# A top-1 mixture of eight low-rank experts: weights held in TensorE, 512 tokens streamed in high and low parts, token weights read back from HBM

## What was changed

The stage now works in groups of four tiles (512 tokens) and units of two experts (128 inner rows, four units a group, 32 in all). The weights are stationary and the tokens move, and the inner rows come out on the partitions, so that the intermediate result isn't turned. Operands are split in a high and a low fp32r part, and three products (high-high, high-low, low-high) stand for one f32 product. The token weights, which must now lie along the free axis and be the same for the 64 partitions of an expert, are turned, stored to HBM and loaded back spread over the partitions, by SyncE. The output comes out with features on the partitions and is turned before it is added. The deferred loads are issued after the second group's weight loads. The first ten tiles are turned and routed ahead of the first unit, and each unit then turns tile n + 10.

The diff, cut:

```diff
--- before.py
+++ after.py
...
-    G, W = 2, 256
...
-    token_moe(nc, env, "l0f", G, W, E, load, route1, route_act, route2, gated=False, mult=mult, prep=prep)
+    Q4 = 4
+    TOK = Q4 * P
+    GROUPS = NT // Q4
+    UNITS = E * R // P
+    N = GROUPS * UNITS
+    TURN, LOGIT = 10, 9
+    PARTS = ((0, 0), (0, 1), (1, 0))
+    wd = nc.dram_tensor("l0_token_weights", [E, T], F32).ap()
+
+    with Stage(env, "l0f") as st:
+        wa = [st.sb(f"a{i}", [P, DC, E * R], F32R) for i in range(2)]
+        wb_ = [st.sb(f"b{i}", [P, UNITS, D], F32R) for i in range(2)]
+        wg = [st.sb(f"g{i}", [P, DC, E], F32R) for i in range(2)]
+        iota = st.sb("iota", [P, E])
+
+        with Stage(env, "l0w") as sw:
+            ps_w = [sw.ps(f"ps_w{u}", [P, TOK]) for u in range(4)]
+            turned, high, low, made = (sw.sem(n) for n in ("turned", "high", "low", "made"))
+            down = [w.bn[:, o].rearrange("p e r -> p (e r)") for o in range(DC)]
+            jobs = [([part[:, c, :] for part in wa], [(w.an[:, j, c * P:(c + 1) * P], P) for j in range(UNITS)]) for c in range(DC)]
+            jobs += [([part[:, 2 * h:2 * h + 2, :].rearrange("p j d -> p (j d)") for part in wb_],
+                      [(down[o][:, j * P:(j + 1) * P], P) for j in (2 * h, 2 * h + 1) for o in range(DC)]) for h in range(UNITS // 2)]
+            jobs += [([part[:].rearrange("p c e -> p (c e)") for part in wg], [(w.gn[:, c * P:(c + 1) * P], E) for c in range(DC)])]
...
+                    pe.wait_ge(w.loaded, w.total)
+                    for k, (_, srcs) in enumerate(jobs):
+                        if k >= 4:
+                            pe.wait_ge(low, k - 3)
+                        for m, (src, n) in enumerate(srcs):
+                            ins = nc.tensor.transpose(ps_w[k % 4][:, m * n:(m + 1) * n], src, env.ident[0:n, 0:n])
+                        ins.then_inc(turned, 1)
+
+                @block.scalar
+                def _(act):
+                    for k, ((hi, lo), srcs) in enumerate(jobs):
+                        act.wait_ge(turned, k + 1)
+                        nc.scalar.activation(hi, ps_w[k % 4][:, 0:len(srcs) * srcs[0][1]], ACT.Copy).then_inc(high, 1)
+
+                @block.vector
+                def _(vec):
+                    for k, ((hi, lo), srcs) in enumerate(jobs):
+                        vec.wait_ge(high, k + 1)
+                        nc.vector.tensor_tensor(lo, ps_w[k % 4][:, 0:len(srcs) * srcs[0][1]], hi.bitcast(F32), ALU.subtract).then_inc(low, 1)
+                    vec.wait_ge(low, len(jobs))
...
+        xn = [st.sb(f"xn{u}", [P, D]) for u in range(4)]
+        xt = [[st.sb(f"xt{u}{i}", [P, Q4, DC, P], F32R) for i in range(2)] for u in range(4)]
+        hs = [st.sb(f"hs{u}", [P, TOK]) for u in range(2)]
+        hh = [st.sb(f"hh{u}", [P, TOK], F32R) for u in range(3)]
+        hl = [st.sb(f"hl{u}", [P, TOK], F32R) for u in range(3)]
+        wb = [st.sb(f"wb{u}", [P, UNITS, TOK]) for u in range(2)]
+        wts = st.sb("wts", [E, TOK])
+        yr = st.sb("yr", [P, DC, TOK])
+        lg = [st.sb(f"lg{u}", [P, Q4, E]) for u in range(2)]
+        m8 = [st.sb(f"m8{u}", [P, Q4, 8]) for u in range(2)]
+        i8 = [st.sb(f"i8{u}", [P, Q4, 8], U32) for u in range(2)]
+        ex = [st.sb(f"ex{u}", [P, Q4, E]) for u in range(2)]
+        idf, tot = st.sb("idf", [P, Q4]), st.sb("tot", [P, Q4])
+        wt = [st.sb(f"wt{u}", [P, Q4, E]) for u in range(2)]
+        ps_h = [st.ps(f"ps_h{u}", [P, TOK]) for u in range(2)]
+        ps_y = [st.ps(f"ps_y{u}", [P, TOK]) for u in range(DC)]
+        ps_x = [st.ps(f"ps_x{u}", [P, TOK]) for u in range(2)]
+        ps_l = st.ps("ps_l", [P, TOK])
+        ps_r = st.ps("ps_r", [P, TOK])
...
+            @block.sync
+            def _(sp):
+                prepare(sp, env)
+                for q in range(GROUPS):
+                    toks = slice(TOK * q, TOK * q + TOK)
+                    sp.wait_ge(w_taken, q + 1)
+                    sp.dma_start(wd[:, toks], wts[:]).then_inc(w_stored, 16)
+                    sp.wait_ge(w_stored, 16 * q + 16)
+                    if q >= 2:
+                        sp.wait_ge(h_done, UNITS * (q - 1))
+                    for e in range(E):
+                        rows = slice(R * (e % 2), R * (e % 2) + R)
+                        sp.dma_start(wb[q % 2][rows, e // 2, :], wd[e:e + 1, toks].to_broadcast([R, TOK])).then_inc(wb_loaded[q % 2], 16)
+                    if q == 1:
+                        env.start_loads(sp)
+
+            @block.tensor
+            def _(pe):
+                prepare(pe, env)
+
+                def turn_x(t):
+                    pe.wait_ge(xn_ready, t + 1)
+                    if t >= 2:
+                        pe.wait_ge(xl_ready, t - 1)
+                    for c in range(DC):
+                        ins = nc.tensor.transpose(ps_x[t % 2][:, c * P:(c + 1) * P], xn[t % 4][:, c * P:(c + 1) * P], env.ident[:])
+                    ins.then_inc(x_turned, 1)
+
+                def logits(t):
+                    q, k = divmod(t, Q4)
+                    pe.wait_ge(xl_ready, t + 1)
+                    if t:
+                        pe.wait_ge(routed, t)
+                    factors = [(c, i, j) for c in range(DC) for i, j in PARTS]
+                    for m, (c, i, j) in enumerate(factors):
+                        ins = nc.tensor.matmul(ps_l[:, 0:E], xt[q % 4][i][:, k, c, :], wg[j][:, c, :], start=(m == 0), stop=(m == len(factors) - 1))
+                    ins.then_inc(logit_ready, 1)
+
+                def turn_w(q):
+                    pe.wait_ge(w_ready, q + 1)
+                    if q:
+                        pe.wait_ge(w_taken, q)
+                    if q >= 3:
+                        pe.wait_ge(y_added, 2 * (q - 2))
+                    for k in range(Q4):
+                        ins = nc.tensor.transpose(ps_r[0:E, k * P:(k + 1) * P], wt[q % 2][:, k, :], env.ident[:])
+                    ins.then_inc(w_turned, 1)
+
+                def up(n):
+                    q, j = divmod(n, UNITS)
+                    if n >= 2:
+                        pe.wait_ge(h_done, n - 1)
+                    factors = [(c, i, m) for c in range(DC) for i, m in PARTS]
+                    for m, (c, i, part) in enumerate(factors):
+                        ins = nc.tensor.matmul(ps_h[n % 2][:].rearrange("p (k n) -> p k n", k=Q4), wa[part][:, c, j * P:(j + 1) * P],
+                                               xt[q % 4][i][:, :, c, :], start=(m == 0), stop=(m == len(factors) - 1))
+                    ins.then_inc(h_ready, 1)
+
+                def down(n):
+                    q, j = divmod(n, UNITS)
+                    pe.wait_ge(lo_ready, n + 1)
+                    if q and j == 0:
+                        pe.wait_ge(y_taken, q)
+                    for d in range(DC):
+                        for m, (i, part) in enumerate(PARTS):
+                            ins = nc.tensor.matmul(ps_y[d][:], wb_[part][:, j, d * P:(d + 1) * P], (hl if i else hh)[n % 3][:],
+                                                   start=(j == 0 and m == 0), stop=(j == UNITS - 1 and m == len(PARTS) - 1))
+                    ins.then_inc(dn_done, 1)
+
+                def turn_y(q, half):
+                    pe.wait_ge(y_taken, q + 1)
+                    pe.wait_ge(w_taken, min(q + 3, GROUPS))
+                    if 2 * q + half:
+                        pe.wait_ge(y_added, 2 * q + half)
+                    for k in range(2):
+                        for d in range(DC):
+                            toks = slice((2 * half + k) * P, (2 * half + k + 1) * P)
+                            ins = nc.tensor.transpose(ps_r[:, k * D + d * P:k * D + (d + 1) * P], yr[:, d, toks], env.ident[:])
+                    ins.then_inc(y_turned, 1)
+
+                for t in range(TURN):
+                    turn_x(t)
+                    if t:
+                        logits(t - 1)
+                    if t == Q4 + 1:
+                        turn_w(0)
+                for n in range(N + 2):
+                    q, j = divmod(n, UNITS)
+                    if n < N:
+                        up(n)
+                    if n + TURN < NT:
+                        turn_x(n + TURN)
+                    if n >= 2:
+                        down(n - 2)
+                    if n + LOGIT < NT:
+                        logits(n + LOGIT)
+                    if (n + 4) % UNITS == 0 and Q4 <= n + 4 < NT:
+                        turn_w((n + 4) // Q4)
+                    if q and j in (2, 3):
+                        turn_y(q - 1, j - 2)
+                for half in range(2):
+                    turn_y(GROUPS - 1, half)
+
+            @block.scalar
+            def _(act):
+                prepare(act, env)
+                on_act()
+
+                def take_x(t):
+                    q, k = divmod(t, Q4)
+                    act.wait_ge(x_turned, t + 1)
+                    if q >= 4:
+                        act.wait_ge(h_ready, UNITS * (q - 3))
```

(184 more changed lines are left out.)

## What the kernel has to compute

```python
def _layernorm(x, axis=-1, eps=1e-05):
    m = jnp.mean(x, axis=axis, keepdims=True)
    v = jnp.var(x, axis=axis, keepdims=True)
    return (x - m) / jnp.sqrt(v + eps)
...
def _L0_ffn_ref(x, A, Bw, Wg):
    B, S, D, R, E = (4, 256, 256, 64, 8)
    SCALING = 64.0 / 16.0
    ...
    logits = jnp.einsum('nd,ed->ne', xf, Wg)
    prob = jax.nn.softmax(logits, axis=-1)
    gate = jnp.argmax(prob, axis=-1)
    prob_sel = jnp.take_along_axis(prob, gate[:, None], axis=1)
    mask = jax.nn.one_hot(gate, E, dtype=xf.dtype)
    h = jnp.einsum('nd,erd->ner', xf, A)
    h = h * mask[:, :, None]
    y = jnp.einsum('ner,eor->no', h, Bw)
    y = y * SCALING * prob_sel
...
x = x + _L0_xattn_ref(_layernorm(x, axis=-1), ctx_2048)
x = x + _L0_ffn_ref(_layernorm(x, axis=-1), L0_ffn_A, L0_ffn_Bw, L0_ffn_Wg)
...
```

## Baseline

| | us |
|---|---|
| median of 3 runs | 3515.44 (3513.55 to 3516.16) |
| the profiled execution's own time | 3512.57 |
| its span in the trace | 3510.8 |
| TensorE busy in the span | 2844.3 (81%) |
| VectorE busy | 1937.1 (55%) |
| ScalarE busy | 1417.3 (40%) |
| GpSimd busy | 922.1 (26%) |

### One profiled run, no edit

The page is one execution under the profiler, slowest core; times in us unless marked ns, Lnnn a source line. Parts: engine busy times, 40 slices in busy tenths (PEclk is TensorE's granted clock), DMA queues, the critical chain, the costliest instruction groups (busy, mean ns, idle before and its releaser), DMA issues. The chain is left out here.

```text
span 3510.8 us, 65234 instructions
## 1 busy us (share of the span) xinstructions
PE 2844.3 (81%) x20739; PEld 1979.0 (56%) x20771; DVE 1937.1 (55%) x3917; ACT 1417.3 (40%) x3151; POOL 922.1 (26%) x866
## 2 busy tenths in 40 slices
PE   1999999996878476389967666967647999999998
PEld 0344444444766233366645556857526888888886
DVE  7899999992652577631166541164554344444333
ACT  0677777775223233233323324513322333333332
POOL 3122222100010565230121051074231322223322
PEclk9999999998999788589987578988878999999999
DMA  6133333313301100311122013432123222222222
GB/s 190 37 106 105 106 106 101 100 52 129 77 15 38 30 21 12 111 48 55 63 75 81 1 79 118 139 96 59 48 97 102 70 69 74 70 73 71 73 75 65
DMA packets 255162, 266.53 MB, mean 76 GB/s; under 512 B 51011, under 2 KB 207328, under 8 KB 254966
## 3 DMA queue, kind: packets, MB, share of 16 engines
q1 hardware_dynamic: 245750, 238.84, 22.7%
q0 software_dynamic: 9216, 25.12, 2.1%
HBM read 184.69 MB, written 83.76 MB: 76 GB/s over the span
## 5 line engine op out<-in xcount | busy, mean ns | idle before, releaser
L683 DVE TENSOR_REDUCE l0a_mx<-l0a_ps_a 128x4 f32<-128x1024 f32 x512 | 597.0, 1217 | 57.1 <-PE l0a_ps_a L559 50.7
L648 ACT ACTIVATE l0a_pr<-l0a_ps_e 128x512 f32<-128x512 f32 x1024 | 534.2, 600 | 115.6 <-PE l0a_ps_e L570 115.4
L3578 POOL TENSOR_TENSOR x_res<-x_res,l3f_wb 128x512 f32<-128x512 f32 x192 | 249.2, 1298 | 652.1 <-ACT x_res L3541 572.8
L3627 DVE TENSOR_TENSOR x_res<-x_res,l3f_ps_u 128x512 f32<-128x512 f32 x192 | 132.2, 688 | 367.8 <-POOL x_res L3578 367.5
L570 PE MATMUL l0a_ps_e<-l0a_q,l0a_k 128*128 128x256 bf16 x2048 | 324.5, 277 | 4.9 <-ACT l0a_pr L648 4.9
L3444 PE MATMUL l3f_ps_g<-l3f_xt,l3e_gate 128*128 128x512 f32 x1152 | 303.8, 399 | 0.0
L3547 ACT ACTIVATE l3f_hh<-x_res 128x512 fp32r<-128x512 f32 x192 | 121.4, 632 | 442.7 <-DVE x_res L3627 442.7
L3444 PE MATMUL l3f_ps_u<-l3f_xt,l3e_up 128*128 128x512 f32 x1152 | 293.7, 390 | 0.0
L586 PE MATMUL l0a_ps_m<-l0a_pr,l0a_v 128*20 128x256 f32 x4096 | 272.4, 384 | 0.1
L570 PEld LDWEIGHTS l0a_ps_e<-l0a_q,l0a_k 128*128 128x128 bf16 x2048 | 146.2, 97 | 196.4 <-ACT l0a_pr L648 129.4
L3472 PE MATMUL l3f_ps_y<-l3f_hh,l3e_down 128*128 128x512 f32 x768 | 238.2, 391 | 16.5 <-DVE l3f_hl L3633 16.5
(11 more groups left out here) (540 smaller groups left out, 5156.3 us busy)
## 6 DMA issues: line engine op xcount, KB each, us to landing
l3f_wb<-l_token_weights SPq DMA_DIRECT2D x128, 192.0 KB, 2.8
l3f_wb<-l_token_weights SPq DMA_DIRECT2D x128, 128.0 KB, 3.0
l0a_q<-l0a_qs SPq DMA_DIRECT2D x128, 96.0 KB
l0a_k<-l0a_ks SPq DMA_DIRECT2D x128, 96.0 KB
slots_in<-zero SPq DMA_DIRECT2D x1, 10240.0 KB, 33.0
l2e_xi<-slots_in SPq DMA_DIRECT2D x80, 128.0 KB, 2.1
slots_out<-l2e_yo SPq DMA_DIRECT2D x80, 128.0 KB, 1.7
l3f_wb<-l_token_weights SPq DMA_DIRECT2D x128, 64.0 KB, 2.6
```

Of the source, the lines that this page charges most:

```text
L648: nc.scalar.activation(pr[(i % 2) * G + g][:], ps_e[n % EB][:], ACT.Exp).then_inc(e_done, 1)
L683: nc.vector.tensor_reduce(mx[t % 2][:, :, 2 * gp:2 * gp + 2, i].rearrange("p c g -> p g c"), ps_a[gp][:], AX.X, ALU.max).then_inc(a_free, 1)
L3578: nc.gpsimd.tensor_tensor(h(n), h(n), wb[n % 2][:], ALU.mult).then_inc(m_done, 1)
L3627: nc.vector.tensor_tensor(h(n), h(n), ps_u[n % 2][:], ALU.mult).then_inc(h_done, 1)
```

## Timing with the edit

About level: a run takes 0.19% more time than it did.

| | before | after |
|---|---|---|
| median us (16 runs each) | 3514.07 (3510.34 to 3518.15) | 3521.18 (3518.18 to 3524.52) |
| span in the trace, us | 3510.8 | 3519.8 |
| TensorE busy, us | 2844.3 | 2833.6 |
| VectorE busy | 1937.1 | 1935.4 |
| ScalarE busy | 1417.3 | 1415.3 |

The changed kernel is slightly slower: ratio 1.0019, 95% interval 1.0011 to 1.0027, or 7.1 us. Most of it, 5.9 us, is there at the end of the changed stage: its last statistics start at 1038.59 us (before: about 1033), and the next stage issues its first load at 1041.29 us where before it was 1035.40. The rest comes behind it, bit by bit: at about 2250 us, where the third layer's experts run, the two traces are 6.4 to 6.7 us apart.

What follows compares the result with a forecast made beforehand. TensorE and VectorE were to bound units at 4.6 us, after a DMA-queue wait. From 951 us, 14 units of 4.6, ten of 3.0, tail 9, clock 2, less 1 end 22 us later than before: 3537 us, range 3521 to 3553.

Steps and rivals of the forecast that it cites:

- What bounds the stage: Changed stage: before, TensorE with its chain of turns, about 5.5 us a tile; after, TensorE and VectorE both near 4.1 us.
- The new form is the faster one by itself: Changed stage: the new form needs less of TensorE; without the idle time the kernel takes about 3500 us.
- The idle time: Changed stage, unit 8: third group's store and loads stand behind the clearing and 32 copies on SyncE's queue; some 39 us idle.
- The way to the other side: DMA queue: small transfers slip past the clearing and copies, idle time vanishes, about 3500 us; chance of faster 0.11.
- The end of the idle time: Changed stage: first ten tiles end near 876 us, queue free near 939, third group's weights land near 951 us.
- The pace of a unit: Changed stage: TensorE 4.1 us, VectorE about 4.2, waiting for each other: 4.6 us for a unit that also prepares a tile.
- GpSimd's subtraction: Changed stage: GpSimd's 1.3 us subtraction hides.
- The last ten units and the tail: End of changed stage: ten units of 3.0 us, tail of 9, 2 for a fallen TensorE clock, less 1 for shorter preparation.

## Review

### Why the prediction was wrong

The forecast was 3537 us, 22 us slower; measured were 3521.2 us, 7.1 us slower. The direction and the mechanism held: the new form is faster by itself, and its token weights waiting behind the deferred transfers cost more than it gains. The step that failed is the size of the terms behind that wait: three terms of the sum were too large, by 16.6 us together.

**What bounds the stage (right before, half right after).** I had TensorE as the bound before, and TensorE and VectorE together after. Before, TensorE was busy for 127.7 of 150 us at full clock and a tile took 5.6 us. In the new form TensorE alone is the bound: it is busy for 50.00 of 50 us, VectorE for 40.30 to 43.37, and a unit, the same share of the work as a tile, takes 3.98 us.

**The new form is the faster one by itself (right, its size underrated).** With the deferred clearing and copies cut into pieces among the token-weight loads, and nothing else changed, the kernel took 3476.1 us, 38.5 less than before (ratio 0.9893, 0.9877 to 0.9910). The forecast for the case without the idle time was 3500 us, 15 less than before.

**The idle time (right, and the main cause of the measured outcome).** The forecast was that the third group's weights would stand behind the clearing of 10 MB and 32 copies, and that some 39 us would be idle. VectorE waited 43.5 us for those weights: SyncE was held by the deferred transfers from 880.69 to 933.39 us and issued the store at 933.44, and unit 8, the first that needs them, ran at 945.63. It could have run at 902.1, where I had 912; since the queue sets the end of the wait, that error made the idle time longer and the forecast no worse. Cutting the same transfers into pieces took 45.1 us off the changed kernel (3521.2 to 3476.1), while the DMA engines stayed 74% busy. So it is the order of issue, not the bandwidth that the transfers take. This is the main cause of the measured outcome: 38.5 us won by the new form and 45.1 lost to the one block of transfers. (They leave 6.6 us and not 7.1, since the kernel before took 3514.6 us in the runs beside the kernel with pieces and 3514.1 in those beside the changed one.)

The store was late for two reasons that no run separates: SyncE couldn't issue it before the copies ahead of it in its program, and once issued it stood behind what was left in the queue. The first is the larger here: 52.7 us pass before the issue, and 3.3 from the issue to the first load's, where it takes 1.5 in an empty queue. On the second, the Trainium skill, page "DMA: Bandwidth & Descriptors", section "Queues, rings and completion order", says that on each DMA engine descriptors are consumed in ring order. The traces agree: with the pieces, a store issued 5.5 us behind a fifth of the clearing needed 4.8 us to the first load's issue instead of 1.5. On the first, the same page of the Trainium skill, in "Issuing engines are not separate DMA queues", calls the sequencer's issue time "usually small relative to the DMA itself". Here it wasn't: the clearing and the 32 copies held SyncE 52.7 us, and the last of them landed an estimated 4 us after that (4.0 us is the median from issue to landing of the last sixteen copies).

**The way to the other side (did not happen).** Had small transfers slipped past the clearing and the copies, the idle time would have vanished. The store was issued only at 933.44 us, 0.05 us after the last copy, so it had no chance to pass them; and the 4.8 us behind a fifth of the clearing show none passing there.

**The end of the idle time (step that missed, 5.4 us).** I put the arrival of the third group's weights at 951 us; unit 8 began at 945.63. The first ten tiles took 1.77 us each and ended near 870 us, not 876, so the deferred loads began at 880.69 instead of 887.

**The pace of a unit (the step that failed most, 9.9 us).** I had TensorE at 4.1 us a unit, VectorE at 4.2, and added 0.4 us for waits between two engines that need nearly the same, 4.6 in all. Measured is 3.98 us, TensorE's own work without a gap, so the added waits aren't there. VectorE is busy for 3.2 to 3.5 us of it. I take the buffers between the engines (two banks, four tiles of x, routing nine tiles ahead) for the reason why neither stops the other, but no run changed them. From unit 8 to unit 22 the trace has 54.5 us (945.63 to 1000.16) where I had 14 times 4.6, or 64.4. Of the difference 8.7 us are 14 times 0.62. The other 1.2 is what two more things leave: when the wait ended TensorE had done part of these units' work already, and it then worked at the lower clock level, 0.50, from 946.87 to about 954 us. That clock costs some 3.5 us by my estimate (half of those 7.1 us), where the sum had 2. Within TensorE's own work the parts were off in both directions, and nearly cancelled by luck: twelve wide matmuls cost 2.96 us instead of 2.6, and the turns and logits 1.0 us instead of 1.5.

**GpSimd's subtraction (step that missed, without cost here).** I let it hide, since GpSimd has time enough. It does have it, but VectorE's normalization of a tile takes 0.38 to 0.42 us without it and 1.07 to 1.38 us beside it. In the changed kernel that lengthens VectorE's work by 0.6 us a unit (2.4 us in the four units from 954.88 us) and costs nothing, as TensorE is the bound. With a third of the wide matmuls left out it is about 1 us a unit, VectorE becomes the bound at 3.9 us, and so only 0.1 us a unit was won in the measured stretch.

**The last ten units and the tail (nearly right, 1.3 us).** Forecast, with 2 us for the clock and less 1 us for the preparation, 40 us; measured 38.7 (1000.16 to the end of the stage at 1038.84). Together the three terms, the end of the wait, the pace and the tail, make 16.6 us: a stage end forecast at 1055.4 and measured at 1038.84.

A wrong guess of the experiments belongs here too. Moving the deferred loads out of the stage, to a stretch where SyncE issued nothing for 90 us, took away the wait and yet gave 3490.5 us, 14 more than in pieces. In the kernel before the same move cost 14.3 us (3528.9 us), since all engines meet within that stretch: the others were done at 1404.0 us, and SyncE only at 1418.75.

### What to carry to other kernels

When a stage begins to depend on small loads of its own, look at everything else its issuing engine has to issue: put transfers that nobody waits for in pieces shorter than the slack between two of those loads, and not in one block ahead of them. Here the pieces held SyncE for 0.6 to 9.2 us, and a fifth of the clearing had landed 10.0 us after its issue, within the 16 us of a group. A block of transfers that costs nothing in one place may cost nearly as much as it lasts in another, here 45.1 of 52.7 us, and a stretch without issues is only free if no meeting of the engines lies in it. For the pace of a pipelined stage with buffers between its engines, take the larger of the two engines' sums, and don't add for waits between them before a row shows one; but ask whether an engine's instructions stay as short beside the others' work, as VectorE's did not.

### What the runs showed of the hardware that I had not expected

- Issuing a DMA is not always short. Of 32 copies of 192 KB behind the clearing of 10 MB the issue of the first held SyncE for 26.89 us (26.74 in the kernel before), the next fifteen 13.63 us together, and the last sixteen 11.46 us, 0.7 each.
- GpSimd's subtraction (128x512, 1.27 to 1.30 us) lengthens some of VectorE's instructions. In the changed kernel, from 870 to 1000 us, the normalization of a tile took 0.38 to 0.42 us where the two didn't overlap, and 1.07 to 1.38 us in all nine cases where they overlapped by more than 0.03 us. In the same stage of the kernel before, where GpSimd did nothing, it took 0.41 us in each of 32 tiles.
- Traffic of 228 GB/s on the DMA engines slowed neither TensorE, VectorE nor GpSimd noticeably, against a queue that carried 65 GB/s with the deferred loads issued after the stage. From 900 to 950 us VectorE was busy for 43.30 us with and 43.37 without that traffic and TensorE for all of the 50; VectorE's product of 128x512 had a median of 682 ns in both, and GpSimd's subtraction 1286 and 1290 ns.
- In the ten prepared tiles TensorE was busy for 19.07 of 20 us and the granted clock stayed at 0.50, the lower of its two levels; it rose at 872 us, after the first six wide matmuls, which began at 868.16. In the kernel before, where narrow and wide matmuls came mixed from the start, the same 20 us had a mean of 0.81. The six logit matmuls took 1.42 us there against 0.73 later. By the Trainium skill, page "TensorE: Matmul & The Clock Gate", section "What's actually happening", the two levels are 1.2 and 2.4 GHz. The trace agrees, with 1.42 against 0.73 us for six logit matmuls.
